# Sigmoid attention with context rows in 6 KB pieces and f16 split products

**Profiler page.** How to read it: one execution, slowest core, us unless ns; L and a number is a source line. 1 busy time by engine, 2 the same in 40 slices (tenths; PEclk the granted TensorE clock), 3 DMA queues, 4 the chain that set the end, 5 groups by cost and what they waited for, 6 DMA issues and landing times. The chain is left out here.

```text
span 4190.3 us, 102801 instructions
## 1 busy us (share of the span) xinstructions
PE 3734.1 (89%) x35756; PEld 2596.3 (62%) x35756; DVE 2728.3 (65%) x5149; ACT 2271.2 (54%) x4737; POOL 1566.2 (37%) x1063
## 2 busy tenths in 40 slices
PE   6776669999999587899999999999869999999868
PEld 3554546666666365588888888888525555555546
DVE  2111528888888743688888888888266667777653
ACT  2112337777777343466666666666235666666623
POOL 0001527777777442232333332332022333333234
PEclk9888889999999798899999999999978999999979
DMA  4444133333333112522112111211322222222302
GB/s 123 138 140 129 49 94 100 94 91 99 96 89 92 61 31 53 194 68 71 59 63 70 66 65 56 70 66 37 150 56 73 69 78 73 73 73 73 103 25 57
DMA packets 224026, 342.39 MB, mean 82 GB/s; under 512 B 26207, under 2 KB 157020, under 8 KB 223102
## 3 DMA queue, kind: packets, MB, share of 16 engines
q1 hardware_dynamic: 211582, 323.73, 26.3%
q0 software_dynamic: 6720, 13.78, 1.3%
q10 hardware_dynamic: 5568, 2.75, 0.3%
HBM read 210.11 MB, written 40.83 MB: 60 GB/s over the span
## 5 line engine op out<-in xcount | busy, mean ns | idle before, releaser
L1274 ACT ACTIVATE a_pThi<-psum 125x512 f16<-125x512 f32 x672 | 380.6, 601 | 430.9 <-PE psum L1155 430.9
L1840 DVE TENSOR_REDUCE a_tops<-psum 112x2 f32<-112x1000 f32 x384 | 444.0, 1195 | 173.5 <-PE psum L1607 173.5
L1376 DVE TENSOR_REDUCE a_tops<-psum 128x1 f32<-128x500 f32 x672 | 435.9, 678 | 100.1 <-PE psum L1142 100.1
L935 DVE TENSOR_REDUCE a_ntop<-psum 125x16 bf16<-125x896 f32 x384 | 417.2, 1086 | 127.0 <-PE psum L745 120.3
L880 POOL TENSOR_TENSOR a_f<-a_p 125x896 f32<-125x896 f32 x192 | 400.6, 2086 | 212.9 <-ACT a_p L824 212.5
L1173 PE MATMUL psum<-a_vhi,a_pThi 125*128 125x128 f16 x2688 | 474.1, 219 | 0.4 <-DVE a_a L1357 0.4
L1173 PE MATMUL psum<-a_vhi,a_pTlo 125*128 125x128 f16 x2688 | 472.6, 219 | 0.0
L1173 PE MATMUL psum<-a_vlo,a_pThi 125*128 125x128 f16 x2688 | 472.2, 219 | 0.0
L1736 ACT ACTIVATE a_p<-psum 125x448 f32<-125x448 f32 x768 | 375.7, 541 | 164.1 <-PE psum L1644 159.5
L1142 PE MATMUL psum<-a_cThi,a_qx 128*128 128x500 f16 x1344 | 431.8, 376 | 18.5 <-issue 14.8
L824 ACT ACTIVATE a_p<-psum 125x448 f32<-125x448 f32 x768 | 375.5, 541 | 122.2 <-PE psum L753 117.6
(11 more groups left out here) (368 smaller groups left out, 8124.9 us busy)
## 6 DMA issues: line engine op xcount, KB each, us to landing
a_ctxT<-in_ctxT SPq DMA_DIRECT2D x96, 750.0 KB, 4.4
a_ks<-a_khi SPq DMA_DIRECT2D x512, 93.8 KB, 2.1
a_ks<-a_klo SPq DMA_DIRECT2D x384, 93.8 KB, 2.1
sa_ctxT<-in_ctxT SPq DMA_DIRECT2D x32, 750.0 KB, 15.3
sa_cx<-in_ctx SPq DMA_DIRECT2D x32, 750.0 KB
a_cx<-in_ctx SPq DMA_DIRECT2D x32, 750.0 KB
qx_scratch<-a_stage SPq DMA_DIRECT2D x4, 3584.0 KB, 10.8
a_qx<-qx_scratch SPq DMA_DIRECT2D x32, 448.0 KB, 3.4
```

What stands on the lines that cost most here:

```text
L935: nc.vector.tensor_reduce(ntop[s % 2][:].rearrange("p (a h) -> p a h", a=2), psum[0:KT, 2 * (s % 2):2 * (s % 2) + 2, 0:HALF].rearrange("p ...
L1274: nc.scalar.activation(pT[s % 2][0][:, 4 * i:4 * i + 4, :].rearrange("p t n -> p (t n)"), psum[0:KT, T_BANK + i, :], ACT.Copy).then_inc(hi ...
L1376: nc.vector.tensor_reduce(tops[:, s, m:m + 1], psum[:, m, 0:500], AX.X, ALU.max).then_inc(tops_done, 1)
L1840: nc.vector.tensor_reduce(tops[0:QTOP, 2 * half:2 * half + 2, i, m], psum[0:QTOP, pair_at(n):pair_at(n) + 2, 0:500], AX.X, ALU.max).then_i ...
```

**Old kernel.**

| What | Value |
|---|---|
| time, median of 3 runs | 4190.12 us (4185.22 to 4194.77) |
| profiled execution: its own time, its span | 4192.19 us, 4190.3 us |
| sigmoid attention: first scores, last output product | 45.8 us, 394.1 us |
| of the span: PE, DVE, ACT busy | 89%, 65%, 54% |
| 180 to 240 us: PE, DVE, ACT busy of 60 us | 48.23, 6.10, 9.15 us |
| 180 to 240 us: granted TensorE clock, DMA share, GB/s | 0.83, 0.45, 133 |
| one sample near 219 us: transposes; scores (f32) | 1.58 us; 2.72 us |
| mean of one: mask on VectorE; sigmoid on ScalarE | 857 ns; 1505 ns |
| mean of one: leave on ScalarE; add, pick of queries and of bias on VectorE | 270 ns; 212, 180, 138 ns |
| fastest slices of 40 to 400 us, in which expert weights arrive | 295, 223 GB/s |

**Computes.**

```python
def _L0_xattn_ref(Q, K, V, K_mask, Wq, bq, Wk, bk):
    Qp = jnp.einsum('bqd,ed->bqe', Q, Wq) + bq
    Kp = jnp.einsum('bkd,ed->bke', K, Wk) + bk
    scores = jnp.einsum('bqe,bke->bqk', Qp, Kp) / math.sqrt(INPUT_SIZE)
    scores = jnp.where((K_mask == 1)[:, None, :], -jnp.inf, scores)
    alpha = jax.nn.sigmoid(scores)
    matched_seq = jnp.einsum('bqk,bkv->bqv', alpha, V)
    return matched_seq
...
x = x + _L0_xattn_ref(_layernorm(x, axis=-1), ctx_1024, ctx_1024, mask, Wq, bq, Wk, bk)
```

**Patch.** The host now stores the context rows as (sample, 125 partitions, 12, 128), so that each partition's 6 KB is contiguous, for the first and the third layer. In the sigmoid attention the queries, the transposed context, the context rows and the masked sigmoids are each split into a leading f16 part (ScalarE copy) and an f16 rest (VectorE subtraction). Scores and output each become three f16 products: leading x leading, leading x rest, rest x leading. The mask carries a factor 2^14 that the output's exit divides out. `cx` is loaded two samples ahead, and a buffer of `ctxT` or `cx` is free for loading when it has been split. In the third layer's attention TensorE gets 34 extra waits on a semaphore, ahead of its loop.

```diff
--- before.py
+++ after.py
@@ -185,6 +185,9 @@
 def sigmoid_attention(ph, xT, xnT, ctxT_d, ctx_d, mask_d, wqT_d, bq_d, wk_d, bk_d, ident, psum, ahead=()):
 
 
+    POWER = 2.0 ** 14
+
+
 
 
 
@@ -197,13 +200,18 @@
         wqT, wk, bq, bk = sb("wqT", [D, DK]), sb("wk", [DK, D]), sb("bq", [DK, 1]), sb("bk", [DK, 1])
         masked = sb("masked", [KT, B, NT], I32)
         keep = sb("keep", [KT, B, NT])
-        qT, qkT, qb = sb("qT", [DK, T]), sb("qkT", [D, T]), sb("qb", [LQ, B])
-        qk, bias = [sb(f"qk{i}", [D, LQ]) for i in range(2)], [sb(f"bias{i}", [LQ, 1]) for i in range(2)]
+        qT, qkT, qb = sb("qT", [DK, T]), sb("qkT", [D, 2, T], F16), sb("qb", [LQ, B])
+        qk, bias = [sb(f"qk{i}", [D, 2, LQ], F16) for i in range(2)], [sb(f"bias{i}", [LQ, 1]) for i in range(2)]
         ctxT = [sb(f"ctxT{i}", [D, LK]) for i in range(2)]
         cx = [sb(f"cx{i}", [KT, NT, D]) for i in range(2)]
 
         sig = [sb(f"sig{i}", [D, LK]) for i in range(2)]
         alpha = [sb(f"alpha{i}", [KT, NT, LQ]) for i in range(2)]
+        a16 = [[sb(f"a16{i}{x}", [KT, NT, LQ], F16) for x in ("hi", "lo")] for i in range(2)]
+        c16 = [[sb(f"c16{i}{x}", [KT, NT, D], F16) for x in ("hi", "lo")] for i in range(2)]
+        cT16 = [[sb(f"cT16{i}{x}", [D, LK], F16) for x in ("hi", "lo")] for i in range(2)]
+        t_hi, t_lo, qk_hi = sem("t_hi"), sem("t_lo"), sem("qk_hi")
+        a_hi, a_lo, c_hi, c_lo = sem("a_hi"), sem("a_lo"), sem("c_hi"), sem("c_lo")
         y = [sb(f"y{i}", [D, D]) for i in range(2)]
         weights_in, mask_in, keep_done, cleared = sem("weights_in"), sem("mask_in"), sem("keep_done"), sem("cleared")
         q_ready, q_done, qk_ready, qk_done, qb_ready, qb_done = map(
@@ -224,18 +232,18 @@
             sp.dma_start(bq[:], bq_d).then_inc(weights_in, 16)
             sp.dma_start(bk[:], bk_d).then_inc(weights_in, 16)
             sp.dma_start(ctxT[0][:], ctxT_d[0]).then_inc(ctxT_in[0], 16)
+            sp.dma_start(cx[0][:], ctx_d[0]).then_inc(cx_in[0], 16)
             sp.dma_start(masked[:], mask_d).then_inc(mask_in, 16)
             sp.dma_start(ctxT[1][:], ctxT_d[1]).then_inc(ctxT_in[1], 16)
-            sp.dma_start(cx[0][:], ctx_d[0]).then_inc(cx_in[0], 16)
+            sp.dma_start(cx[1][:], ctx_d[1]).then_inc(cx_in[1], 16)
 
             def step(k):
-                for j, _, last in samples(k):
+                for j, _, _ in samples(k):
                     if not (isinstance(k, int) and k == NPAIR - 1):
-                        reach(sp, s_ready, k, 2, j + 1)
+                        reach(sp, t_lo, k, 2, j + 1)
                         sp.dma_start(ctxT[j][:], ctxT_d[2 * k + j + 2]).then_inc(ctxT_in[j], 16)
-                    if not last:
-                        reach(sp, o_ready, k, 2, j)
-                        sp.dma_start(cx[1 - j][:], ctx_d[2 * k + j + 1]).then_inc(cx_in[1 - j], 16)
+                        reach(sp, c_lo, k, 2, j + 1)
+                        sp.dma_start(cx[j][:], ctx_d[2 * k + j + 2]).then_inc(cx_in[j], 16)
             over_pairs(sp, step, PEELED)
             for to, source, loaded in ahead:
                 sp.dma_start(to, source).then_inc(loaded, 16)
@@ -268,12 +276,13 @@
                 last.then_inc(sigT_ready, 1)
 
             def scores(k, j):
-                pe.wait_ge(ctxT_in[j], (k + 1) * 16)
+                reach(pe, t_lo, k, 2, j + 1)
                 reach(pe, picked, k, 4, 2 * (j + 1))
                 reach(pe, sig_done, k, 2, j)
                 for m in range(3):
-                    last = nc.tensor.matmul(psum[0:LQ, m, 0:500], qk[j][:], ctxT[j][:, m * 500:(m + 1) * 500],
-                                            start=True, stop=True)
+                    for x, (q, c) in enumerate(((0, 0), (0, 1), (1, 0))):
+                        last = nc.tensor.matmul(psum[0:LQ, m, 0:500], qk[j][:, q, :], cT16[j][c][:, m * 500:(m + 1) * 500],
+                                                start=x == 0, stop=x == 2)
                 last.then_inc(s_ready, 1)
 
             def turn(k, j):
@@ -285,12 +294,13 @@
             def output(k, j):
 
                 i = 1 - j
-                reach(pe, alpha_done, k, 2, j)
-                pe.wait_ge(cx_in[i], (k + j) * 16)
+                reach(pe, a_lo, k, 2, j)
+                reach(pe, c_lo, k, 2, j)
                 reach(pe, y_done, k, 2, j - 1)
                 for t in range(NT):
-                    last = nc.tensor.matmul(psum[0:LQ, O_BANK, 0:D], alpha[i][:, t, :], cx[i][:, t, :],
-                                            start=t == 0, stop=t == NT - 1)
+                    for x, (of, c) in enumerate(((0, 0), (0, 1), (1, 0))):
+                        last = nc.tensor.matmul(psum[0:LQ, O_BANK, 0:D], a16[i][of][:, t, :], c16[i][c][:, t, :],
+                                                start=t == 0 and x == 0, stop=t == NT - 1 and x == 2)
                 last.then_inc(o_ready, 1)
 
             def step(k):
@@ -315,17 +325,42 @@
                 nc.scalar.activation(qT[:, c * CH:(c + 1) * CH], psum[0:DK, c, 0:CH], ACT.Identity,
                                      bias=bq[:]).then_inc(q_done, 1)
 
+            for c in range(NCH):
+                act.wait_ge(qk_ready, c + 1)
+                nc.scalar.activation(qkT[:, 0, c * CH:(c + 1) * CH], psum[:, 4 + c, 0:CH], ACT.Copy).then_inc(qk_hi, 1)
             act.wait_ge(cleared, 4)
+
+            def context(k, j):
+                act.wait_ge(ctxT_in[j], (k + 1) * 16)
+                reach(act, s_ready, k, 2, j - 1)
+                nc.scalar.activation(cT16[j][0][:], ctxT[j][:], ACT.Copy).then_inc(t_hi, 1)
+
+            context(0, 0)
 
             def leave(k, j):
 
                 i = 1 - j
                 reach(act, o_ready, k, 2, j)
                 reach(act, yT_ready, k, 2, j - 2)
-                nc.scalar.activation(y[i][0:LQ, :], psum[0:LQ, O_BANK, 0:D], ACT.Copy).then_inc(y_done, 1)
+                nc.scalar.activation(y[i][0:LQ, :], psum[0:LQ, O_BANK, 0:D], ACT.Copy,
+                                     scale=1.0 / POWER).then_inc(y_done, 1)
+
+            def leading(k, j):
+
+                i = 1 - j
+                reach(act, alpha_done, k, 2, j)
+                reach(act, o_ready, k, 2, j - 2)
+                nc.scalar.activation(a16[i][0][:], alpha[i][:], ACT.Copy).then_inc(a_hi, 1)
 
             def step(k):
-                for j, first, _ in samples(k):
+                for j, first, last in samples(k):
+                    act.wait_ge(cx_in[j], (k + 1) * 16)
+                    reach(act, o_ready, k, 2, j - 1)
+                    nc.scalar.activation(c16[j][0][:], cx[j][:], ACT.Copy).then_inc(c_hi, 1)
+                    if not first:
+                        leading(k, j)
+                    if not last:
+                        context(*((k, 1) if j == 0 else (k + 1, 0)))
                     reach(act, s_ready, k, 2, j + 1)
                     reach(act, sigT_ready, k, 2, j - 1)
                     nc.scalar.activation(
@@ -334,6 +369,7 @@
                     if not first:
                         leave(k, j)
             over_pairs(act, step, PEELED)
+            leading(NPAIR, 0)
             leave(NPAIR, 0)
 
         @block.vector
@@ -343,10 +379,12 @@
                 nc.vector.memset(sig[i][:], 0.0).then_inc(cleared, 1)
             dve.wait_ge(mask_in, 16)
 
-            nc.vector.tensor_scalar(keep[:], masked[:], 1.0, None, ALU.not_equal).then_inc(keep_done, 1)
+            nc.vector.tensor_scalar(keep[:], masked[:], 1.0, POWER, ALU.not_equal, ALU.mult).then_inc(keep_done, 1)
             for c in range(NCH):
                 dve.wait_ge(qk_ready, c + 1)
-                nc.vector.tensor_copy(qkT[:, c * CH:(c + 1) * CH], psum[:, 4 + c, 0:CH]).then_inc(qk_done, 1)
+                dve.wait_ge(qk_hi, c + 1)
+                nc.vector.tensor_tensor(qkT[:, 1, c * CH:(c + 1) * CH], psum[:, 4 + c, 0:CH], qkT[:, 0, c * CH:(c + 1) * CH],
+                                        ALU.subtract).then_inc(qk_done, 1)
             dve.wait_ge(qb_ready, 1)
             nc.vector.tensor_scalar(qb[:], psum[0:LQ, 0, 0:B], SCALE, None, ALU.mult).then_inc(qb_done, 1)
             dve.wait_ge(qk_done, NCH)
@@ -356,19 +394,26 @@
             def pick(k, j):
 
                 b = 2 * k + j
-                nc.vector.tensor_copy(qk[j][:], qkT[:, bass.ds(b * LQ, LQ)]).then_inc(picked, 1)
+                nc.vector.tensor_copy(qk[j][:], qkT[:, :, bass.ds(b * LQ, LQ)]).then_inc(picked, 1)
                 nc.vector.tensor_copy(bias[j][:], qb[:, bass.ds(b, 1)]).then_inc(picked, 1)
+
+            def context(k, j):
+                reach(dve, t_hi, k, 2, j + 1)
+                reach(dve, s_ready, k, 2, j - 1)
+                nc.vector.tensor_tensor(cT16[j][1][:], ctxT[j][:], cT16[j][0][:], ALU.subtract).then_inc(t_lo, 1)
 
             def mask(k, j):
 
                 i = 1 - j
                 b = 2 * k + j - 1
                 reach(dve, sigT_ready, k, 2, j)
-                reach(dve, o_ready, k, 2, j - 2)
```

(22 more changed lines are left out.)

**Forecast.** With the DMA queue's bound gone, VectorE was to set a loop sample at about 7.1 us: 4 us less for each of 26, 104 us; about 3 from peeled samples offset a longer start. 4190 - 104 = 4086 us, range 4050 to 4130.

**Outcome.** New time over old: 0.9877, so faster.

| Kernel | Median | Executions | Ratio to before, 95% interval |
|---|---|---|---|
| before | 4187.67 us | 4172.2 to 4194.77 (4) | 1 |
| the change | 4136.40 us | 4120.04 to 4143.95 (4) | 0.9877 [0.9842, 0.9913] |

The change is 1.2% faster, about 51 us. 104 us were forecast, and the time lies above the stated range. The profiled execution (4120.04 us, span 4118.2 us) is the fastest of the four.

What follows compares the result with a forecast made beforehand.

Steps and rivals of the forecast that it cites:

- the stated range: Whole kernel: 4050 to 4130 us around 4086 us, with chances of 0.93 faster, 0.04 the same and 0.03 slower.
- The bound named: Sigmoid attention loop: the DMA queue, with two 750 KB loads a sample at 133 to 144 GB/s, sets the 11.08 us.
- The step that failed: Sigmoid attention loads: 6 KB pieces and loads two samples ahead remove the queue bound; 1.5 MB in 7 us, about 220 GB/s.
- The engines' sum: Sigmoid attention sample: VectorE longest at about 7.1 us: 5.8 of work, some 0.9 waiting for alpha's leading part, and semaphores.
- The terms as given: VectorE per sample: new subtractions of 1.75, 1.7 and 0.85 us; with mask, picks and add, 5.8 us.
- The f16 rates: Sigmoid attention on TensorE, from third-layer f16 products: 36 output products about 2.0 us, scores 1.9 us a sample.
- The third layer gave nothing: Third layer: bound by TensorE, so shorter loads give nothing; its 34 extra waits cost under 2 us.

**Why the prediction was wrong.**

The main cause: the load of a sample's context rows runs on five of the 16 DMA engines, because its tile has 125 partitions, and it still sets the sample's time after the change. During such a load the DMA share is 0.31, five sixteenths, at 129 GB/s. With the same rows padded to 128 partitions, and nothing else altered, the load ran at 369 GB/s in its middle with a share of 0.88, a sample of the loop fell from 8.28 to 6.53 us (26 of the 32 samples run in the loop), and the kernel from 4136 to 4060 us.

The Trainium skill says why 125 is a bad number. Its page "DMA: Bandwidth & Descriptors", section "Why a DMA increments its semaphore by 16 and not by 1", states that a transfer is put on the largest number of engines, up to 16, that divides the size of the slowest dimension on both sides. For 125 that is 5, for 128 it is 16. The trace agrees: the share of 0.31 is 5/16, and of the counts up to 16 that divide 128 only 16 itself allows a share of 0.88.

Point by point:

- **The bound named was right.** The prediction said that the DMA of the context rows, and not TensorE, sets the 11.08 us of a loop sample. With the rows stored as 128 partitions of 6 KB and nothing else changed, the kernel before went from 4192.76 to 4076.72 us; with the f16 products as well, from 4184.68 to 4059.96 us.
- **The step that failed is the next one**: that 6 KB pieces and loads two samples ahead take this bound away, since 1.5 MB in 7 us is about 220 GB/s and the slices with expert weights reach that. But in the trace of before those slices have DMA shares of 0.82 and 0.79, and the transposed context, at 330 GB/s, 0.89: they are loads on far more than five engines. The context rows had a rate of their own in that trace, 105 GB/s at a share of 0.36 while such a load was alone. It stood there to be read; the prediction took the mean of both loads, 133 to 144 GB/s "with the DMA engines not half busy", as a sign of room. A share under a half was no room: as far as the share tells, five engines were full, and the others had nothing to do. At 129 GB/s one load takes 5.95 us, with the transposed context 8.3 us by this estimate: too long for a sample of 7.1. With the load on 16 engines the loop moved 238 GB/s, so the rate that was wanted was there to be had.
- **What the parts gave.** The new layout alone, with f32 products, took 4137.45 us, as much as the whole change with 4136.40 and, again, 4145.31 us. The f16 products, splits and early loads with 512 B pieces in this attention took 4188.23 us, no gain (ratio 1.0003 [0.9988, 1.0019]). So all of the measured gain is the larger pieces; the f16 products were hidden behind the load. The pieces act in two ways: the rate of the load rises from 105 to 129 GB/s, and the issue of the transposed context holds the queue for 0.35 us in the median and no longer for 9.25. What each is worth was not measured apart. With the load on 16 engines the f16 products show: 4076.72 us with f32 products, 4059.96 us with f16.
- **The engines' sum was a little too high, not too low.** Predicted were 7.1 us by VectorE; with the load out of the way a sample took 6.53 us. VectorE was busy 132.16 of the 163.3 us of 25 such samples, 5.3 us each and not 5.8. The terms as given add up to 5.7, and consecutive instructions overlap in part, while their durations were added whole: in the change one subtraction runs from 204.42 to 205.28 us and the next begins at 205.20.
- **The f16 rates carried over.** 36 output products of one sample start at 205.34 us and the next series at 207.50: 2.16 us, 2.0 predicted.
- **The third layer gave nothing**, as predicted: its output products take 1200.2 us before and 1200.3 us after.
- **The range was too narrow** on the side of a bound that stays. With the rate that stood in the trace of before, 105 GB/s, a load takes 7.3 us and a sample 9.6: 4190 - 26 x 1.4 = 4154 us. With the 129 GB/s that only the runs after showed, 8.3 us a sample gives 4190 - 26 x 2.8 = 4117 us. The executions of the change, 4120 to 4153 us, lie between the two.

What stays open is why one execution of the change has samples of 8.28 us and another of 9.57. Both have the load on five engines, and ScalarE waits for it in both, 64.3 and 91.6 us. From 100 to 280 us the DMA share is 0.53 in the one and 0.52 in the other, at 187 and 157 GB/s: the engines are as busy and move less. Why is not known. The narrow load alone does not explain the spread: the eight executions of the change lie between 4120 and 4153 us and the four with 128 partitions between 4058 and 4065, but the four of the layout alone, also on five engines, lie within some 11 us (4132.31 to 4143.47), and so do the four with 128 partitions and f32 products (4073.36 to 4084.32).

**What to carry to other kernels.**

A DMA share is a mean over 16 engines: look at a stretch in which one transfer is alone, and read the share in sixteenths before you call a queue idle. Where a load's partition count is no multiple of 16, try one that is, by padding if need be. Measured here are 125 against 128 alone: three partitions of zeros were worth 76 us, more than new products, splits and early loads together. A change that removes work behind a bound shows nothing until the bound is gone, so price the bound that stays by its own rate, not by a rate that other transfers reach.

**What was not expected of the hardware.**

- Twelve times larger pieces raised the rate of the load on five engines only from 105 to 129 GB/s; the number of engines raised it from 129 to 369 GB/s.
- While a load in 512 B pieces was under way, the issue of the load behind it held its queue for 9.25 us in the median, with 6 KB pieces for 0.35 us.
- TensorE's clock fell after some of its waits. In the loop of the change the granted clock was 0.91 on the mean (100 to 280 us), in the padded kernel, whose TensorE waits for VectorE by at most 0.9 us, 1.00 (79.7 to 243 us). After a wait of 2.48 us for VectorE the products of the change start 0.107 us apart, against 0.056 us in the sample before (205.34 to 207.31 us for the starts of 36), ahead of which it had waited 2.00 us:

```profile
213.82 0.31 PE L302 MATMUL psum<-sa_c161hi,sa_a161hi 125*56 125x128 f16 x1 [2.48 <-DVE sa_a161lo L416]
...
213.92 0.31 PE L302 MATMUL psum<-sa_c161lo,sa_a161hi 125*56 125x128 f16 x1
...
214.03 0.31 PE L302 MATMUL psum<-sa_c161hi,sa_a161lo 125*56 125x128 f16 x1
```

The windows of the two series and of the wait between them (the columns as above) show the two levels, 1.00 (2.4 GHz) and 0.50 (1.2 GHz) of the granted clock, and a TensorE that was busy 0.04 us of the 2.5 before the fall:

```profile
205.40:207.30 1.90, 1.90 (x35) 1.90 (x36) 1.90 (x2) 1.90 (x2) 0.00 (x0) 1.00 0.32 133
211.30:213.80 2.50, 0.04 (x1) 0.00 (x0) 0.89 (x2) 2.50 (x3) 0.00 (x0) 0.99 0.59 218
214.50:217.00 2.50, 2.50 (x26) 2.50 (x25) 2.50 (x3) 1.02 (x1) 0.00 (x0) 0.50 0.32 133
```
